# The next step's first window is summed one slot early, ahead of the FFN's first layer

**Profile.** The page is one execution under the profiler, slowest core; times in us unless marked ns, Lnnn a source line. Parts: engine busy times, 40 slices in busy tenths (PEclk is TensorE's granted clock), DMA queues, the critical chain, the costliest instruction groups (busy, mean ns, idle before and its releaser), DMA issues.

```text
span 6864.1 us, 116739 instructions
## 1 busy us (share of the span) xinstructions
PE 6020.5 (88%) x41926; PEld 5313.3 (77%) x41926; DVE 3523.0 (51%) x10192; ACT 1379.2 (20%) x3437; POOL 1659.8 (24%) x1634
## 2 busy tenths in 40 slices
PE   6888868888888888886299999999999999999999
PEld 2333357877877787786299999999999999999998
DVE  3222246666666766664554444444445444444443
ACT  1111101111111111111022222222222222222222
POOL 0000057777777777772000000000000000000000
PEclk9999979999999999997699999999999999999999
DMA  3333333333333333332400000000000000000000
GB/s 144 133 122 128 129 123 105 100 102 101 100 101 103 100 100 102 102 99 70 153 5 7 5 6 5 5 6 5 7 5 6 5 5 7 5 6 5 6 5 5
DMA packets 206132, 399.82 MB, mean 58 GB/s; under 512 B 76120, under 2 KB 144864, under 8 KB 199296
## 3 DMA queue, kind: packets, MB, share of 16 engines
q0 software_dynamic: 77616, 212.05, 11.0%
q10 hardware_dynamic: 21168, 115.61, 4.3%
q1 hardware_dynamic: 107296, 71.48, 3.6%
HBM read 265.50 MB, written 128.45 MB: 57 GB/s over the span
## 4 chain that ended last, share of the span: by engine, by line
PE 46%; DVE 2%; issue 1%; ACT 1%; ACTq 0%; DVEq 0%
PE ps_y L1586 16%; PE ps_y L1558 10%; PE ps_h L1549 10%; PE ps_seg L1570 7%; PE ps_seg L1526 1%; ACT ring L1279 1%; DVE z L1019 1%; DVE z L1022 1%; PE ps_t L1617 0%; DVE st L726 0%; PE ps_t L1344 0%; DVE xa L1028 0%; DVE y L1025 0%; PE ps_t L1535 0%; ACT std L1252 0%
## 5 line engine op out<-in xcount | busy, mean ns | idle before, releaser
L492 POOL DMA_INDIRECT ring<-table,idx x1617 | 1654.1, 1023 | 1445.8 <-DVE idx L669 966.3
L1586 PE MATMUL ps_y<-ring,acc 128*128 128x128 f32 x9604 | 1231.4, 281 | 156.5 <-ACT ring L1279 156.5
L1586 PEld LDWEIGHTS ps_y<-ring,acc 128*128 128x128 f32 x9604 | 1163.8, 196 | 177.2 <-ACT ring L1279 174.8
L1322 ACT ACTIVATE hid<-ps_h,eb_sb 128x128 f32<-128x128 f32 x1568 | 448.1, 368 | 1896.2 <-PE ps_h L1549 1896.2
L1392 PEld LDWEIGHTS ps_seg<-onehot,ring 128*128 128x128 f32 x6468 | 754.4, 195 | 47.9 <-DMA ring<-table,idx 45.2
L1392 PE MATMUL ps_seg<-onehot,ring 128*128 128x64 f32 x6468 | 753.1, 277 | 43.4 <-DMA ring<-table,idx 43.4
L1558 PE MATMUL ps_y<-arena,hid 128*128 128x256 f32 x3136 | 773.2, 391 | 0.9 <-DVE w_sb L1093 0.8
L1549 PEld LDWEIGHTS ps_h<-hT,arena 128*128 128x128 f32 x6272 | 758.0, 192 | 18.0 <-issue 0.3
L1570 PE MATMUL ps_seg<-ring 128*128 128x128 f32 x4998 | 675.2, 275 | 105.9 <-DVE ring L1123 105.9
L1549 PE MATMUL ps_h<-hT,arena 128*128 128x128 f32 x6272 | 763.5, 275 | 0.0
L1570 PEld LDWEIGHTS ps_seg<-ring 128*128 128x128 f32 x4998 | 618.0, 192 | 109.8 <-issue 106.1
(11 more groups left out here) (224 smaller groups left out, 5177.8 us busy)
## 6 DMA issues: line engine op xcount, KB each, us to landing
table<-arena ACTq DMA_DIRECT2D x49, 2048.0 KB, 6.6
ring<-table,idx POOLq DMA_INDIRECT x1617
arena<-in_ew SPq DMA_DIRECT2D x2, 4096.0 KB, 19.5
xa<-in_x SPq DMA_DIRECT2D x49, 128.0 KB, 5.2
xb<-in_x SPq DMA_DIRECT2D x49, 128.0 KB, 2.8
base_d<-base ACTq DMA_DIRECT2D x49, 128.0 KB
w_sb<-base_d SPq DMA_DIRECT2D x7, 896.0 KB, 6.0
x_d<-w_sb SPq DMA_DIRECT2D x7, 896.0 KB, 7.8
```

The lines of the kernel that those rows point to most:

```text
L492: pool.indirect_dma_start(ring[:, s, t, :], None, table0, bass.IndirectOffsetOnAxis(ap=idx[:, s, t:t + 1], axis=0)).then_inc(l0["rows"][s] ...
L1322: ins = act.activation(hid[:, (e % 2) * EHID + c * P:(e % 2) * EHID + (c + 1) * P], ps_h[e % 2][:, c * P:(c + 1) * P], ACT.Relu, bias=eb1_ ...
L1586: ins = pe.matmul(ps_side[:, k * P:(k + 1) * P], rows, edge_sum[c % 2][:, j * P:(j + 1) * P], start=(b == 0 and k == 0), stop=(b == BUCKET ...
```

**Starting point.**

| what | value |
|---|---|
| time, median of 3 runs | 6862.18 us (6862.11 to 6864.01) |
| profiled execution: its own time | 6865.86 us |
| profiled execution: its span | 6864.1 us |
| TensorE matmuls (PE), busy | 6020.5 us, 88% |
| VectorE (DVE), busy | 3523.0 us, 51% |
| ScalarE (ACT), busy | 1379.2 us, 20% |
| GpSimd (POOL), busy | 1659.8 us, 24% |
| mean granted TensorE clock | 0.945 of full speed |

**Computes.**

```python
transformed = jnp.einsum('ni,rio->rno', h, weight)          # 16 relations
msg = transformed[rel_type, src] * norm
out = jax.ops.segment_sum(msg, dst, num_segments=h.shape[0])
...
h = jax.nn.gelu(jnp.einsum('bkd,dh->bkh', sel, w1) + b1)
y = jnp.einsum('bkh,hd->bkd', h, w2) + b2
...
x = x + _L0_gnn_ref(_layernorm(x, axis=-1), L0_gnn_weight, edge_weight1, src, dst, edge_type_16)
x = x + _L0_ffn_ref(_layernorm(x, axis=-1)[None], L0_ffn_attention_mask, L0_ffn_wr, ...)[0]
x = x + _L1_gnn_ref(_layernorm(x, axis=-1), src, dst, edge_weight, L1_gnn_W1, ...)
x = x + _L1_ffn_ref(_layernorm(x, axis=-1)[None], L1_ffn_Wg, L1_ffn_bg, ...)[0]
```

**Patch.** The sum of slot 0 of step i + 1 is issued in step i, after the third of the four table products and in front of `hidden0`. VectorE adds that window after `node_norm`, and then writes slot 0's row numbers and one-hots for step i + 2. The first slot's sum, its addition and the row numbers of step 1 stand ahead of the first step, and the last two steps are written out of the loop.

```diff
--- before.py
+++ after.py
@@ -304,8 +304,9 @@
 
             with eng.If(early):
                 first()
-                with eng.Fori(2, STEPS - 1) as i:
+                with eng.Fori(2, STEPS - 2) as i:
                     step(i)
+                step(STEPS - 2)
                 step(STEPS - 1)
                 last()
             with eng.Else():
@@ -847,7 +848,8 @@
                 more = not (isinstance(i, int) and i == STEPS - 1)
                 nodes = not (isinstance(i, int) and i == 0)
                 first = rank_begin(i)
-                for s in range(SLOTS):
+                rank_split(i, 0, first)
+                for s in range(1, SLOTS):
                     add_window(i, s)
                     if nodes and s == SLOTS - 1:
                         dve.wait_ge(l0["acc"][s], i + 1)
@@ -860,6 +862,11 @@
                 rank_split(i, SLOTS, first)
                 if nodes:
                     node_norm(i - 1)
+                if more:
+                    add_window(i + 1, 0)
+                    if not (isinstance(i, int) and i == STEPS - 2):
+                        prepare(i + 2, 0)
+                if nodes:
                     node_route(i - 1)
                 rank_end(i)
                 if nodes:
@@ -869,6 +876,8 @@
                 for s in range(SLOTS):
                     prepare(0, s)
                 zero_acc()
+                add_window(0, 0)
+                prepare(1, 0)
                 step0(0)
                 step0(1)
 
@@ -1476,8 +1485,8 @@
                 ins.then_inc(d0["y"], 1)
 
             def step0(i):
+                more = not (isinstance(i, int) and i == STEPS - 1)
                 nodes = not (isinstance(i, int) and i == 0)
-                sum_slot(i, 0)
                 rank_tiles(i, 0)
                 sum_slot(i, 1)
                 rank_tiles(i, 1)
@@ -1489,6 +1498,8 @@
                     sums_back(i - 1)
                 rank_tiles(i, 3)
                 table_tiles(i, 2)
+                if more:
+                    sum_slot(i + 1, 0)
                 if nodes:
                     hidden0(i - 1)
                 table_tiles(i, 3)
@@ -1496,6 +1507,7 @@
                     output0(i - 1)
 
             def first0():
+                sum_slot(0, 0)
                 step0(0)
                 step0(1)
```

**Predicted.** The prediction took a TensorE and VectorE loop of about 46.5 us as the bound; 1.25 - 0.8, about 0.5 us more per step over 47 steps, about 23 us, gave 6885 us, 8 times in 10 between 6852 and 6908 us.

**Outcome.** The edit cost 3.5% of the run time.

| | kernel before | changed kernel |
|---|---|---|
| median | 6863.1 us (6862.11 to 6867.97, 4 runs) | 7108.56 us (7094.39 to 7114.68, 4 runs) |
| ratio to before | | 1.0354, 95% interval 1.0341 to 1.0366 |
| profiled execution: time, span | 6865.86, 6864.1 us | 7094.39, 7092.6 us |
| mean granted TensorE clock | 0.945 | 0.916 |
| a step of the second part, from one second FFN layer to the next | 45.63 and 46.53 us in turn | 50.6 to 51.5 us, mostly 51.25 us (the first 50.18, the last two 43.35 and 44.05) |

The kernel is slower by 245 us; 6885 us was forecast. The steps of the second part carry it: the profiled span grew by 228.5 us (this execution was the fastest of the four), 227 us of it over the 47 steps, 5.1 us in each of the like ones.

A forecast was written before the change was run, and what follows sets the result against it.

The forecast's parts named there:

- What bounds the stage: Second part's step: a TensorE and VectorE loop of about 46.5 us binds, not gathers; earlier gathers alone buy nothing.
- Where the idle time goes: From before `h` to the step's head, where TensorE stands still 4.1 us awaiting VectorE's one-hots.
- About 0.5 us more per step: Second part: sum sticks out 1.25 us before `h`, rank products start 0.8 us earlier; about 23 us over 47 steps.
- its rival: Gathers hold steps back more, or FFN's first layer speeds up without idle time: 1 us a step, 6815 us; faster: 0.13.

**Why the prediction was wrong.**

**The main cause.** The changed kernel takes 7108.56 us against 6863.1 because TensorE now idles 4.27 us at the head of each step, its clock is at 1.2 GHz when work comes again (granted 0.50 for 14.8 us, from the first rank product, the first matmul of `rank_tiles`, through slot 1's sum into the table product behind it), and the stretch from the first rank product to the third table product (the third `table_tiles`) takes 29.35 us in place of 22.13. Filling the gap with four products that nobody reads, and changing nothing else, gives 6800.55 us. The same idle time put into the old kernel by one more wait, with no work moved, gives 7353.09 us in a single run, 490 us more: 10 us a step for 4.1 us of waiting.

**What bounds the stage: right.** The forecast took the loop through TensorE and VectorE as the bound and gave the earlier row numbers no value. With the sum moved alone and the row numbers and one-hots left in place the kernel took 7104.39 us, against 7108.56 us with both, and in neither did the gathers hold TensorE. The margin to them is small, though: once steps fall to some 44 us, gathered rows become a wait (last section).

**Where the idle time goes: right.** The forecast moved it from before `h` (the normed block, which the FFN's transposes read) to the step's head, where the sum had covered VectorE's end of one block and its one-hots for the next. Said: 4.1 us of idle time; the wait is 4.27 us. The sum was said to stick out by 1.25 us behind the third table product; it is 1.32 us. The rank products were to start 0.8 us earlier; they start 0.43 us earlier. Of the difference 0.16 us is that VectorE's one-hots end 4.20 us behind the second layer in place of 4.04, since its small operation ahead of them takes 0.42 us in place of 0.24, and 0.23 us is the time from their end to the first product, which the forecast left out.

**The step that failed: that idle time costs only its own length.** "About 0.5 us more per step" (1.25 us that the sum sticks out, less 0.8 us gained at the head) was summed from durations at the clock that each piece had in the old order. With low clocks kept out the reordering alone does cost little: 44.3 us a step with the new gap filled, against 43.3 us in the better steps of the old order with its wait filled, so 1.0 us rather than 0.5; the two terms as measured, 1.32 and 0.43 us, give 0.9 us. But a duration doesn't stay with its piece of work: slot 1's sum takes 9.28 us behind the open gap and 4.85 us behind the filled one. The row that showed this was in hand: before the change the FFN's first layer, behind a wait of 3.40 us, took 6.65 and 5.50 us in turn at a granted clock of 0.54 and 0.67; at full clock it takes 3.82 us. The forecast used that only in its rival, as a possible gain when that wait is filled. The gain came (13.88 us from the transposes to the end of the second layer became 10.59), and what it left out was the other end of the move: +7.22 us behind the new wait. The two together are the +3.9 us a step that the sum lacked; with -0.43 and +1.32 it makes the 4.82 us seen.

**Why the two places don't cancel.** The low clock lasts longer at the new place. Before, work ran at granted 0.50 for 6.70 us, in the first layer above all; half of that, an estimate of 3.4 us, is what it costs, and the stretch from the transposes to the end of the second layer has become 3.29 us shorter. Now it is 14.82 us, by the same estimate 7.4 us, and 7.22 us are measured: the rank products take 2.28 us in place of 1.17, slot 1's sum 9.28 in place of 4.86, and the rank and table products behind it 1.7 us more. Why the low clock lasts twice as long behind the wait of 4.27 us as behind that of 3.40 us is open: the two waits differ in length, and the work behind them in kind. That filling the old wait helps as well is shown by the kernel before with three unread products there: 6806.42 us.

The Trainium skill, page "TensorE: Matmul & The Clock Gate", section "Part 1: The HAM clock gate (the "warmup" mystery)", says that the throttled clock is the default and that activity releases it, with levels of 1.2 and 2.4 GHz. The trace agrees on the levels, 0.50 behind the 4.27 us wait and 1.00 in slot 2's sum of the same step, and on the way back up, which comes while TensorE works.

The Trainium skill, page "TensorE: Matmul & The Clock Gate", section "HAM oscillation — how this bites in real kernels", describes a loop that pays this in every iteration, because a wait for a transfer comes back in each. Here the wait is for VectorE, and the trace agrees: 29 waits of 4.27 us on average (123.8 us) in 29 steps, with the sum behind them at 9.49 us where it takes 5.02 at full clock.

**What to carry to other kernels.**

When work on TensorE is moved, price the place that it leaves as well as the place it goes to: idle time there costs its own length and then the work behind it at the low clock, here 4.1 us of waiting and 6 us of slower work in the old order, and 7.2 us of slower work behind 4.27 us in the new one. Durations of a timeline hold only at the clock of their stretch, so read the granted clock beside them, and look for a product that is slower than its like. Where a wait can't be removed, products that nobody reads can hold the clock, but they have to end before the wait does: nine of them gave 7000.16 us, four 6800.55 us.

**What the runs showed that was not expected.**

- The clock also fell in steps without a long wait. With the gap filled by four products, two steps of 47 took 52.08 us and the rest 42.6 to 44.3 us (the first, 50.17 us, apart). In a slow one the waits are those of any other step, and yet the clock is low from the third table product on:

```profile
2073.79 1.16 PE L1424 MATMUL ps_seg<-arena,ones_bf 128*128 128x459 bf16 x9 [1.11 <-DVE arena L777]
...
2076.94 2.90 PE L1440 MATMUL ps_y<-arena 128*128 128x102 f32 x18 [1.57 <-DVE arena L791]
2079.63 9.53 PE L1401 MATMUL ps_seg<-onehot,ring 128*128 128x64 f32 x44
```

  The granted clock of that last sum:

```profile
2079.63:2088.95 9.32, 9.32 (x45) 9.32 (x45) 3.27 (x6) 0.00 (x1) 7.19 (x8) 0.50 0.47 116
```

  With nine products in the gap 8 of 47 steps fell at the same place. What picks these steps is open; nothing was run on it.
- A float32 product of 128x128 by 128x512 shows as two entries in the trace (18 for nine) and 7.89 us for nine, 0.88 us each, twice what was planned.
- The changed kernel with its gap filled is faster than the kernel before, 0.9908, though the filled old order has steps as short as 43.3 us. In that one the clock is still low in part of about half of the steps, and the gathers have become a limit: with three products in the wait for `h`, GpSimd never waits for row numbers between 1000 and 3100 us. From 1500 to 3000 us it makes 1105 gathers one behind the other, 1.36 us each with the pause between them, so 33 of them take 44.8 us, and the mean step is 44.9 us. Filling the waits better could therefore give the old order little more; this is worked out from the trace, and no run shows it.
